# A graph layer's edge sum: one gather for each edge tile into a ring of 32 buffers, one accumulator

### What does this kernel compute?

```python
deg = segment_sum(ones, row, N)
w = dinv_sqrt[row] * dinv_sqrt[col]
h = segment_sum(w[:, None] * x[col], row, N)     # row = src, col = dst of an edge
h = leaky(h @ W + b)
x = x + h + mix(xn)      # mix: linear attention, LayerNorm, FFN, LayerNorm
x = x + experts(layernorm(x))   # top 2 of 8
```

### Which lines change?

GpSimd gathers each of the 416 tiles once, in an unrolled loop, into a ring of 32 buffers; the indices come directly from `dst_i`, and the gather has no bound. It waits until `summed` shows that the buffer's last tile can no longer be in use, counted as if the path had made all its block moves. SyncE waits for each gather's semaphore in order and raises one counter, `s_landed`. TensorE loads the group's tile numbers from the path, works out slot and count in registers and waits for the counter. There is one accumulator, so each addition waits for the one before. VectorE builds the one-hot matrices of group g+2 between the additions of group g. ScalarE's index copies are gone, and combine scales and transposes one tensor.

```diff
-        h_odd = carve(arena_b, at, NT * D)
+        RING = 32
+        ring = carve(arena_b, at, RING * D)
...
+            def add_step(g, u, at_block):
+                if u == 0:
+                    dve.wait_ge(summed, g * R + R)
+                if u or i_is_late(g):
+                    dve.wait_ge(added, g * R + u)
+                block_h = h_all[:, ds(at_block * D, D)]
+                V.tensor_tensor(block_h, block_h, step_sum(u), ALU.add).then_inc(added, 1)
...
+            def sum_and_hots(g, half):
+
+                at_block = group_at(g)[1]
+                next_tile, next_block = group_at(g + 2)
+                for u in range(R):
+                    add_step(g, u, at_block[u])
+                    make_hot(half, u, next_tile[u], next_block[u])
...
             def pass2(i, b, t, tail):
                 if i_is_late(t):
-                    sum_rows(t - 1)
+                    sum_and_hots(t - 1, 1 - b)
...
-                make_hots(t + 1, 1 - b)
...
             def ffn_back(i, b, t, tail):
-                sum_rows(t + (FF - 1))
+                sum_and_hots(t + (FF - 1), b)
...
-                make_hots(t + (FF + 1), b)
...
             def edge_steps(turn, half):
                 g = turn * 2 + half
+                pe.reg_load(tiles, path[0:1, ds(g * R, R)])
                 for u in range(R):
-                    pe.wait_ge(gathered[half * R + u], 16 * (turn + 1))
+                    t = pe.snap(tiles[u], min_val=0, max_val=ET - 1)
+                    slot = nc.s_assert_within(pe.snap((t & (RING - 1)) * D), 0, (RING - 1) * D)
                     pe.wait_ge(hot_ready, g * R + u + 1)
                     if u % 2 == 0 and i_is_late(g):
                         pe.wait_ge(added, g * R + (u + 2 - R))
-                    T.matmul(step_sum(u), hot_of[half][u], rows_of[half][u], start=True,
+                    pe.wait_ge(s_landed, pe.snap((t & 511) + 1, min_val=1, max_val=ET))
+                    T.matmul(step_sum(u), hot_of[half][u], ring[:, ds(slot, D)], start=True,
                              stop=True).then_inc(summed, 1)
...
             def combine_front(i, b, t, tail):
-                pe.wait_ge(c_sc[b], 2 * (i + 1))
+                pe.wait_ge(c_sc[b], i + 1)
                 pe.wait_ge(c_T[b], i)
-                for k in range(KC):
-
-                    for h in (exp_k[b], exp_q[b]):
-                        last = T.matmul(bank(b)[:, k * P:(k + 1) * P], h[:, k * P:(k + 1) * P], ident[:, :],
-                                        start=(h is exp_k[b]), stop=(h is exp_q[b]))
-                last.then_inc(c_tp[b], 1)
+                turn2(bank(b), lambda k: exp_k[b][:, k * P:(k + 1) * P], c_tp[b])
...
-                for h, to in ((h_all, exp_k[b]), (h_odd, exp_q[b])):
-                    A.activation(to, h[:, ds(t * D, D)], ACT.Copy, scale=dinv[:, ds(t, 1)]).then_inc(c_sc[b], 1)
+                A.activation(exp_k[b], h_all[:, ds(t * D, D)], ACT.Copy, scale=dinv[:, ds(t, 1)]).then_inc(c_sc[b], 1)
...
             pool.wait_ge(s_ytab, 32)
             pool.wait_ge(s_path, 1)
-            G.memset(h_odd, 0.0).then_inc(s_hzero, 1)
             pool.wait_ge(s_moe0, 48)
             pool.wait_ge(m_kv[0], 1)
...
-                    pool.reg_add(bound, zero_reg, NP_ - 1)
-                    at = half * R + u
-                    G.indirect_dma_start(out=rows_of[half][u], out_offset=None, in_=y_table,
-                                         in_offset=bass.IndirectOffsetOnAxis(ap=idx_g[:, at:at + 1], axis=0),
-                                         bounds_check=bound, oob_is_err=True).then_inc(gathered[at], 16)
...
+            for j in range(ET):
+
+                if j % 4 == 0 and j >= 2 * R:
+                    pool.wait_ge(s_landed, j + 4 - 2 * R)
+                if j >= RING:
+                    pool.wait_ge(summed, j - RING + NT)
+                G.indirect_dma_start(out=ring[:, (j % RING) * D:(j % RING + 1) * D], out_offset=None, in_=y_table,
+                                     in_offset=bass.IndirectOffsetOnAxis(ap=dst_i[:, j:j + 1], axis=0),
+                                     oob_is_err=False).then_inc(gathered[j % (2 * R)], 16)
...
+            for j in range(ET):
+                sp.wait_ge(gathered[j % (2 * R)], 16 * (j // (2 * R) + 1))
+                sp.sem_inc(s_landed, 1)
```

More of the change, by code:

```diff
@@ L145, in gps_layer @@
         H_AT = E * FC * D + E * F - NT * D
[L146 to L149, removed]
+        odd = H_AT - R * P
+        hot_odd = [carve(arena_b, odd + u * P, P) for u in range(R)]
+        assert NT * D + SC + RING * D <= odd and RING & (RING - 1) == 0 and RING > NT
         iota_lo = carve(arena_b, at, LO_F, BF16)
@@ L163, in gps_layer @@
         zero_w = rows_g[0]
-        rows_of, hot_of = (rows_g, rows_odd), (hot_g, hot_odd)
+        hot_of = (hot_g, hot_odd)
         e0, EB = 4 * D + D, -(-EC // 2)
@@ L203, in gps_layer @@
         path = sb("path", [1, PC * P], I32)
-        idx_g = sb("idx_g", [P, 2 * R], I32)
         stats = sb("stats", [P, NT, 6])
@@ L275, in gps_layer @@
         s_tile = sem("s_tile"); s_xn = sem("s_xn"); s_means = sem("s_means"); a_s = sems("a_s")
-        idx_ready = sem("idx_ready"); gathered = sems("gathered", 2 * R)
+        gathered = sems("gathered", 2 * R); s_landed = sem("s_landed")
         hot_ready = sem("hot_ready"); summed = sem("summed"); added = sem("added")
@@ L524, in group_at, with make_hot @@
                 return at_tile, at_block
+            def make_hot(half, u, at_tile, at_block):
+                V.tensor_scalar(hot_of[half][u], iota[:, 0:P], block_at[:, ds(at_block, 1)],
+                                src_f[:, ds(at_tile, 1)], ALU.add, ALU.is_equal).then_inc(hot_ready, 1)
             def make_hots(g, half):
@@ L529, in make_hots @@
                 for u in range(R):
-                    V.tensor_scalar(hot_of[half][u], iota[:, 0:P], block_at[:, ds(at_block[u], 1)],
-                                    src_f[:, ds(at_tile[u], 1)], ALU.add, ALU.is_equal).then_inc(hot_ready, 1)
+                    make_hot(half, u, at_tile[u], at_block[u])
+            def add_step(g, u, at_block):
[5 more added lines that the diff above has]
+                V.tensor_tensor(block_h, block_h, step_sum(u), ALU.add).then_inc(added, 1)
             def sum_rows(g):
@@ L596, in _ @@
             dve.wait_ge(s_prow, 16)
-            dve.wait_ge(s_hzero, 3)
+            dve.wait_ge(s_hzero, 2)
             dve.wait_ge(s_ytab, 32)
             make_hots(0, 0)
+            make_hots(1, 1)
             node_tiles(dve, pass2)
-            sum_rows(FF - 3)
-            make_hots(FF - 1, 0)
+            sum_and_hots(FF - 3, 0)
             base[0] += NT * per
@@ L615, in ffn_front @@
                 if not i_is_late(t):
-                    sum_rows(FF - 2)
-                    make_hots(FF, 1)
+                    sum_and_hots(FF - 2, 1)
             def ffn_back(i, b, t, tail):
-                sum_rows(t + (FF - 1))
+                sum_and_hots(t + (FF - 1), b)
                 c = Chain(dve, s_tile, base_x1 + t * 2)
@@ L632, in _ @@
             for g in range(FF + NT, GROUPS):
-                sum_rows(g - 1)
                 if g + 1 < GROUPS:
-                    make_hots(g + 1, (g + 1) % 2)
+                    sum_and_hots(g - 1, (g + 1) % 2)
+                else:
+                    sum_rows(g - 1)
                 if g == FF + NT:
@@ L941, in _ @@
             pe.wait_ge(s_reps, 4 * 16)
+            pe.wait_ge(s_prow, 16)
+            tiles = [pe.alloc_register(f"pe_tile{u}") for u in range(R)]
             def edge_steps(turn, half):
                 g = turn * 2 + half
+                pe.reg_load(tiles, path[0:1, ds(g * R, R)])
                 for u in range(R):
-                    pe.wait_ge(gathered[half * R + u], 16 * (turn + 1))
+                    t = pe.snap(tiles[u], min_val=0, max_val=ET - 1)
+                    slot = nc.s_assert_within(pe.snap((t & (RING - 1)) * D), 0, (RING - 1) * D)
                     pe.wait_ge(hot_ready, g * R + u + 1)
@@ L1153, in _ @@
             staggered(act, pass1_front, pass1_back, peel=True)
[L1156 to L1170, removed]
             def pass2(i, b, t, tail):
@@ L1176, in pass2 @@
                 A.activation(exp_q[b], qT_all[:, ds(t * D, D)], ACT.Copy).then_inc(in_place[b], 1)
-                indices(i + b, 1 - b)
             node_tiles(act, pass2)
-            indices(FF // 2, 0)
-            indices(FF // 2, 1)
             def ffn(i, b, t, tail):
@@ L1193, in ffn @@
                                  bias=b1_col[:, o:o + 1]).then_inc(a_hT[b], 1)
-                indices(i + (FF // 2 + 1), b)
             act.wait_ge(s_small, 7 * 16)
             node_tiles(act, ffn)
-            for g in range(FF + NT + 1, GROUPS):
-                indices(g // 2, g % 2)
             act.wait_ge(added, STEPS)
```

### Where does the old version spend its time?

The page is one execution under the profiler, slowest core; times in us unless marked ns, Lnnn a source line. Parts: engine busy times, 40 slices in busy tenths (PEclk is TensorE's granted clock), DMA queues, the critical chain, the costliest instruction groups (busy, mean ns, idle before and its releaser), DMA issues.

```text
span 1469.6 us, 24883 instructions
## 1 busy us (share of the span) xinstructions
PE 1122.0 (76%) x5733; PEld 893.6 (61%) x5734; DVE 898.1 (61%) x2426; ACT 406.5 (28%) x1394; POOL 782.6 (53%) x758
## 2 busy tenths in 40 slices
PE   0496768367676777777777768971799999999994
PEld 0495545234343434556556537771699999999994
DVE  7765788656777676666766747888444444444441
ACT  0003556121111112223222205523233333333331
POOL 5002555477777777777777766800244444444431
PEclk9999788666878777987888968955799999999997
DMA  6000010133333333333333332379222222222223
GB/s 164 0 1 1 1 58 0 32 87 100 99 99 98 100 100 101 100 99 99 99 99 100 100 94 75 98 233 314 59 36 36 36 36 37 39 36 38 38 36 102
DMA packets 78776, 113.27 MB, mean 77 GB/s; under 512 B 27373, under 2 KB 60369, under 8 KB 78546
## 3 DMA queue, kind: packets, MB, share of 16 engines
q0 software_dynamic: 31872, 72.62, 20.1%
q1 hardware_dynamic: 46866, 40.22, 8.9%
HBM read 95.26 MB, written 20.74 MB: 79 GB/s over the span
## 4 chain that ended last, share of the span: by engine, by line
PE 50%; DVE 19%; POOL 10%; issue 9%; DMA 7%; DVEq 2%; ACT 2%; POOLq 1%; ACTq 0%; SPq 0%
PE ps L1074 14%; PE ps L1083 13%; POOL arena_w L1339 4%; PE ps L856 4%; PE ps L951 4%; DVE arena_b L381 3%; POOL arena_b L1339 3%; PE ps L977 3%; DVE arena_b L382 3%; PE ps L863 3%; DMA arena_w<-y_table,idx_g 3%; PE ps L883 2%; DMA arena_b<-y_table,idx_g 2%; PE ps L987 2%; DVE arena_b L541 2%
## 5 line engine op out<-in xcount | busy, mean ns | idle before, releaser
L1339 POOL DMA_INDIRECT arena_w<-y_table,idx_g x224 | 227.8, 1017 | 84.1 <-issue 38.4
L1339 POOL DMA_INDIRECT arena_b<-y_table,idx_g x216 | 219.2, 1015 | 65.8 <-issue 35.0
L1387 POOL DMA_INDIRECT x_rows<-arena_w,token_of x56 | 108.8, 1944 | 228.8 <-DVE arena_w L819 217.4
L541 DVE TENSOR_TENSOR arena_b<-arena_b,ps 128x256 f32 (+1 forms) x440 | 154.7, 418 | 106.1 <-PE ps L951 90.1
L1074 PEld LDWEIGHTS ps<-arena_w,arena_b 128*128 128x128 f32 x1792 | 210.8, 193 | 2.8
L1074 PE MATMUL ps<-arena_w,arena_b 128*128 128x128 f32 x1792 | 211.0, 276 | 0.0
L951 PE MATMUL ps<-arena_w 128*128 128x256 f32 x448 | 161.3, 481 | 58.6 <-DMA arena_w<-y_table,idx_g 37.0
L1083 PE MATMUL ps<-arena_b,arena_w 128*128 x896 | 202.5, 379 | 0.0
L1246 ACT ACTIVATE arena_w<-ps,arena_b 128x128 f32<-128x128 f32 x448 | 128.0, 369 | 268.7 <-PE ps L1074 268.7
L951 PE MATMUL ps<-arena_b 128*128 128x256 f32 x432 | 156.0, 487 | 51.9 <-DMA arena_b<-y_table,idx_g 28.4
L1167 ACT ACTIVATE idx_g<-arena_a 128x1 int32 x440 | 85.8, 203 | 364.2 <-DMA arena_w<-y_table,idx_g 170.7
(11 more groups left out here) (218 smaller groups left out, 1578.3 us busy)
## 6 DMA issues: line engine op xcount, KB each, us to landing
arena_b<-in_L_ffn_W SPq DMA_DIRECT2D x1, 8192.0 KB, 27.4
arena_a<-in_L_ffn_W SPq DMA_DIRECT2D x1, 8192.0 KB, 23.2
arena_w<-y_table,idx_g POOLq DMA_INDIRECT x224, 2.8
x_rows<-arena_w SPq DMA_DIRECT2D x27, 128.0 KB, 1.7
arena_b<-y_table,idx_g POOLq DMA_INDIRECT x216, 2.8
x_rows<-arena_b SPq DMA_DIRECT2D x1, 3200.0 KB, 21.3
out_x<-x_rows SPq DMA_DIRECT2D x1, 3125.0 KB, 11.8
arena_b<-in_x SPq DMA_DIRECT2D x1, 3072.0 KB
```

Source lines behind the costliest of these rows:

```text
L541: V.tensor_tensor(block_h, block_h, step_sum(u), ALU.add).then_inc(added, 1)
L1339: G.indirect_dma_start(out=rows_of[half][u], out_offset=None, in_=y_table, in_offset=bass.IndirectOffsetOnAxis(ap=idx_g[:, at:at + 1], axi ...
L1387: G.indirect_dma_start(out=x2_rows, out_offset=bass.IndirectOffsetOnAxis(ap=token_of[:, t:t + 1], axis=0), in_=yt[b], in_offset=None, boun ...
```

### How fast was the old version?

| what | us |
|---|---|
| measured, median of 3 (lowest to highest) | 1469.15 (1469.05 to 1471.81) |
| span of the profiled execution | 1469.6 |
| PE, DVE, ACT, POOL busy in the span | 1122.0, 898.1, 406.5, 782.6 |
| 500 to 600 us: PE, DVE, ACT, POOL busy | 74.62, 68.19, 22.57, 76.84 |
| 900 to 950 us (combine): PE, DVE, ACT, POOL busy | 50.00, 45.45, 28.66, 42.65 |

### What was expected?

GpSimd's gathers bound the stretch: 32 us for fewer gathers plus 10 us head start give 1427 us, VectorE taking over 1374 us. Between them, with a gather cheaper by a tenth, 69 us go: 1400 us, range 1362 to 1436 us.

### What happened to the run time?

The edit saved 3.3% of the run time.

The changed kernel takes 1421.53 us (1421.14 to 1422.27), the kernel before beside it 1469.97 us: ratio 0.9667, 95% interval 0.9653 to 0.9681. The profiled execution spans 1419.4 us after 1469.6 us, 50.2 us less.

The account below looks back on a forecast made before the run.

Parts of the forecast that it names:

- GpSimd sets the pace: Gather stretch before the change: GpSimd starts a gather every 1.31 or 1.32 us, with 0.30 us between two, whatever the releaser.
- TensorE's eight steps: Gather stretch: TensorE's eight steps fill 8 x 0.481 = 3.8 us of a 10.5 us group, by their modelled ends.
- 24 gathers fewer, 32 us: Gather stretch: 416 tiles gathered and not 440, which saves 24 x 1.32 = 32 us.
- The gather cheaper by a tenth: Gathers on GpSimd: without the bound's register and check each costs a tenth less than 1.32 us, in the likeliest case.
- A head start of about 10 us: Start of the gathers: without index copies and path, perhaps 10 us of ScalarE's 25.4 us wait becomes a head start.
- VectorE takes over at 8.5 to 9 us a group if the gather is cheaper: Gather stretch: VectorE's cycle then bounds; 55 groups of 8.8 us are 484 us, 95 us less, kernel 1374 us.
- the two cases: Whole kernel: gather still at 1.32 us gives 1427 us, VectorE taking over gives 1374 us; about equal weight.
- Halving the combine stage's scaling and transposes gives nearly nothing: Combine stage: halving this work should save nearly nothing, as GpSimd's three operations for each tile bound the stage.
- the 42 us for fewer gathers and the head start: Gather stretch: 32 us for fewer gathers and perhaps 10 us of head start, giving 1427 us at 1.32 us a gather.
- the VectorE waits: Gather stretch: some VectorE waits stay in the likeliest case beside the cheaper gather, so 69 us go in all.
- The strongest way to a slower kernel: Ahead of matmuls: new work lengthens TensorE's and VectorE's cycle; at 11.0 us a group, 1495 us; chance of slower 0.08.

### Why was the prediction right in direction and range, and 21.5 us too low?

The kernel went from 1469.97 to 1421.53 us. The cause is GpSimd's row of gathers, which set the pace before the change and sets it after: fewer of them, a shorter one, and an earlier start bring the last gather forward by 72.2 us. Against it stands a loss of 23.1 us in the combine stage, where TensorE's clock now stays at half.

**GpSimd sets the pace: right.** The forecast read this from a gap of 0.30 us between gathers whatever released them. With 24 useless gathers added to the changed kernel it took 1450.15 us, 28.6 us more; with the bound of before on every gather 1450.06 us, 28.5 us more. Beside it the forecast put TensorE's eight steps at 8 x 0.481 = 3.8 us. That is a misreading: a step is two TensorE instructions (880 for 440 steps). Nothing hung on it, and the figure is near by luck: sixteen in a row take 3.47 us at the full clock (605.71 us in the trace after).

**24 gathers fewer, 32 us: right in size.** By the trace they are 24 x 1.32 = 31.7 us at the old pace, and 24 added again cost 28.6 us at the new one.

**The gather cheaper by a tenth: right in kind, too large.** It went from 1.32 to 1.25 us, a twentieth. With the bound put back its median was again 1012 ns (946 ns without), so the saving is the bound's and not that of the unrolled loop or of the index copies that ended. It is worth 28.5 us of kernel time.

**A head start of about 10 us: right in worth, not in how.** The first gather starts 22.7 us earlier, not 10, but gather 33 then waits 10.1 us, until 25 steps are summed. Holding the first gather of the changed kernel back until the path was in SBUF, as before, moved it by 19.5 us and cost 10.8 us.

**VectorE takes over at 8.5 to 9 us a group if the gather is cheaper: half right.** VectorE's cycle was 9.1 us, just above that, but only while it caught up with the tiles gathered ahead, until somewhere past 440 us; GpSimd's gathers ran on without a break meanwhile. Eight gathers take 8 x 1.25 = 10.0 us, more than VectorE's cycle, so GpSimd set the end of the stage. By the forecast's own terms VectorE wouldn't have taken over either: a gather cheaper by a tenth is 1.19 us, 9.5 us for eight. The even weight between the two cases was too hopeful: a path through VectorE from end to end wasn't near.

**Halving the combine stage's scaling and transposes gives nearly nothing, since GpSimd bounds it: this step failed.** The premise held for the kernel before: with four of the eight transposing instructions left out it took 1472.21 us against 1470.98 us. But the change costs 23.1 us by the trace: 24 tiles take 85.5 us where they took 62.4 us. TensorE had eight instructions of transposing for each tile and now has two. At the full clock a tile with eight took TensorE 2.58 us, just under GpSimd's 2.62 us. With two instructions its granted clock stays at 0.50 (1.2 GHz) from the first tile of the stage to its last, a tile takes TensorE 3.58 us, and this is more than GpSimd's path takes. Two runs from opposite sides show it. The changed kernel with each transpose issued twice (four instructions for each tile) had the clock rise in the third tile and at 1.00 from there on, the 24 tiles in 62.5 us, and took 1404.85 us against 1421.53 us. The kernel before with nothing changed but these transposes (two instructions in place of eight, the second accumulator's sums left out) had the clock at 0.50, its tiles in 85.5 us, and took 1489.25 us against 1470.43 us.

Without these 23.1 us the changed kernel would take about 1398 us (an estimate: 1421.5 - 23.1), and that 1400 us lies so near is in part luck. It was the middle between two cases, with 27 us for the cheaper gather beyond the 42 us for fewer gathers and the head start. A tenth of 1.32 us on 416 gathers would be 55 us; 28.5 us came, and the VectorE waits that were set against the 55 us didn't. For the combine stage the forecast read which engine had the longest busy time in the stage at the clock of before, and took that clock as given.

**The strongest way to a slower kernel, register work and waits lengthening the cycle to 11 us: didn't happen.** The two register instructions ahead of an edge product take 0.036 and 0.055 us in the trace, and VectorE's pairs of an addition and a one-hot start every 0.59 to 0.63 us within a group, though each addition waits for the one before. A group took 9.1 us on average where VectorE led and 10.0 us where GpSimd did.

In the trace after, the clock was 0.50 through a combine stage in which TensorE's rows show it busy all the time. The Trainium skill, "TensorE: Matmul & The Clock Gate", section "What's actually happening", says that throttling is the default and that activity releases it; by that rule less TensorE work can be slower, and the two runs agree (0.50 with two transposing instructions a tile, 1.00 with four). The same page, section "Part 4: PE-mode transpose", says that a transpose doesn't count as busy for the gate in the same way. Here two more transposes for each tile were all that changed, the clock went from 0.50 to 1.00, and the added transposes themselves ran at 273 ns in place of 421 ns. So in this mix with other products the transposes didn't keep the full clock away, and the measurement decides.

### What carries over to other kernels?

When a change takes work off TensorE in a stage that TensorE doesn't bound, work out the stage once more at half its clock: here 3.58 us for a tile against a bound of 2.60 us, a loss of 23 us for six instructions fewer a tile. For a row of gathers on GpSimd count the starts: each cost about its pace in full here (1.19 of 1.25 us), and a bound that the data can't break costs a twentieth of it. An earlier start is worth only what the ring lets through: of 19.5 us here 10.8 us, as gather 33 had to wait. Whether a deeper ring, or a wait that counts the block moves really made, would keep the rest wasn't run.

### What did the runs show of the chip that was not expected?

- The half clock is kept by a TensorE whose rows show it busy for 10.00 of 10 us: the busy share in the profile doesn't tell that the clock will rise. In the changed kernel it stayed at 0.50 for all 25 tiles, and with two transposes more for each tile it rose in the third. There the rows show TensorE busy for 8.16 of 10 us at 1.00 (850 to 860 us).
- Adding work that is of no use made the kernel 16.7 us faster. Its executions spread more: 1401.51 to 1409.24 us against 1421.14 to 1422.27 us without it. Why they spread wasn't looked into.
- A product with the identity in float32 is two TensorE instructions in the trace and a transpose is one; each takes 0.27 us at the full clock.
- The bound of an indirect gather of 128 rows costs GpSimd 0.066 us (medians of 1012 and 946 ns).

What isn't settled is how much work, and of which kind, brings the clock up: only two, four and eight instructions a tile were seen.
